# Attention values with the queries on the partitions, the sums of ones beside them, and 32x32 output projections

## The diff under test

- Values: the stationary operand is now a 32-query slice of PT (128x32) and the moving one is `Vm`, widened to 9 columns per head, of which the ninth holds ones; 18 columns go through per matmul, 16 matmuls per window in place of 4 of 128 columns and 8 of 64. The result has queries on the partitions and one sum per head and query.
- Division: VectorE alone, for all pairs, three pairs behind: a reciprocal of 128x16, a multiplication of 128x128. The copies to `raw` and GpSimd's multiplications are gone.
- Each pair's result is transposed back by TensorE (`turn_back`) and copied by ScalarE to `OT`; two of them stand after the values in step 5 and two in step 6, the rest after the loop.
- Output projection: 32x32 tiles with one 32-row weight in place of 128x128 ones with half their rows zero, all of it after the loop.
- Zeros and ones of `Vm` are written by GpSimd (VectorE before); GpSimd clears `pad` of the next layer at the start instead of near the end of the attention.
- One of the last additions to x goes by GpSimd, the others by VectorE.

```diff
-    Vm = [mem.sb(f"Vm{u}", [P, NW, P]) for u in range(NROW)]
-    same_head = mem.sb("same_head", [P, 2, C])
+    Vm = [mem.sb(f"Vm{u}", [P, NW, NQ * 2, 2, HD + 1]) for u in range(NROW)]
     X, mx = ([mem.sb(f"{n}{i}", [P, *size]) for i in range(DEEP)] for n, size in (("X", (2, CH)), ("mx", (4 * NH,))))
     PT = [[mem.sb(f"PT{i}{w}", [P, 4, P]) for w in range(2)] for i in range(2)]
-    inv = [mem.sb(f"inv{i}", [P, 2, TOK]) for i in range(2)]
-    On = mem.sb("On", [P, NW, 2, TOK])
-    raw = [mem.sb(f"raw{i}", [P, 2, P + TOK]) for i in range(2)]
+    inv = [mem.sb(f"inv{i}", [P, 2, 2 * NH]) for i in range(2)]
+    On = mem.sb("On", [P, NPAIR, P])
+    OT = [mem.sb(f"OT{r}", [P, NW // 2, P]) for r in range(NROW)]
...
-    def sums_bank(j, w):
-
...
     def sums_of(j, w):
 
-        return sums_bank(j, w)[:, 2 * P * w:2 * P * (w + 1)].rearrange("p (k q) -> p k q", k=2)
+        bank = flat[0] if (j, w) == (LAST, 1) else O
+        return bank[:, 0:SUMS].rearrange("p (w g e) -> p w g e", w=2, e=HD + 1)
+
+    def part_of(j, w):
+
+        return j if j < LAST or w == 0 else j + 1
...
-        dst = Vm[r][TOK * i:TOK * i + TOK, odd:NW:2, :].rearrange("p w (c i d) -> p w c i d", i=2, d=HD)[:, :, :, i, :]
+        dst = Vm[r][TOK * i:TOK * i + TOK, odd:NW:2, :, i, 0:HD]
...
+        for r in range(NROW):
+            nc.gpsimd.memset(Vm[r][:, :, :, :, :], 0.0).then_inc(s["v_zero"], 1)
+        pool.wait_ge(s["v_zero"], NROW)
+        for r in range(NROW):
+            for i in range(2):
+                nc.gpsimd.memset(Vm[r][TOK * i:TOK * (i + 1), :, :, i, HD:HD + 1], 1.0).then_inc(s["v_ones"], 1)
...
-        def multiply(j):
-            first = 2 * (j % (NW // 2))
...
-        nc.vector.memset(same_head[:, :, :], 0.0).then_inc(s["heads_zero"], 1)
-        dve.wait_ge(s["heads_zero"], 1)
...
-        def divide(j, w, count):
-
...
+        def divide(j, w=None):
+
+            windows = slice(0, 2) if w is None else slice(w, w + 1)
+            dve.wait_ge(s["pv_done"], 2 * j + windows.stop)
+            count = part_of(j, w) + 1
+            sums, inverse = sums_of(j, w)[:, windows], inv[j % 2][:, windows, :]
+            dst = On[:, j, :].rearrange("p (w g d) -> p w g d", w=2, d=HD)[:, windows]
+            nc.vector.reciprocal(inverse.rearrange("p w (g o) -> p w g o", o=1), sums[:, :, :, HD:HD + 1]).then_inc(s["inv_ready"], 1)
             dve.wait_ge(s["inv_ready"], count)
-            if r > 0:
-
...
+            spread = inverse.rearrange("p w (g o) -> p w g o", o=1).broadcast_to([P, windows.stop - windows.start, 2 * NH, HD])
+            nc.vector.tensor_tensor(dst, sums[:, :, :, 0:HD], spread, ALU.mult).then_inc(s["normed"], 1)
+
+        def add_rows(pieces):
+            for dst, src in pieces:
+                nc.vector.tensor_tensor(dst, src, dst, ALU.add).then_inc(s["x_added"], 1)
...
+                divide(j - 3)
         for w in range(2):
             add_bias(LAST, w)
             maximum(LAST, w)
-            divide(LAST - 3 + w, None, LAST - 2 + w)
-        divide(LAST - 1, None, LAST)
+            divide(LAST - 3 + w)
+        divide(LAST - 1)
+        for w in range(2):
+            divide(LAST, w)
         statistics(0, SHIFT, WS, 3, 0)
+        dve.wait_ge(x_loaded, 16)
+        dve.wait_ge(s["proj_done"], 2)
         for w in range(2):
-            divide(LAST, w, LAST + 1 + w)
-        dve.wait_ge(x_loaded, 16)
...
+            add_rows([kept_piece(w)])
+        for w in range(2):
+            dve.wait_ge(s["proj_done"], 3 + w)
+            for half in range(2):
+                add_rows(last_pieces(half, w))
+        statistics(1, RQ - SHIFT, SHIFT, 3, 2 + 2 + 4)
+        statistics(2, 0, SHIFT, 4, 2 + 2 + 4)
...
-        def copy_sums(j):
-            act.wait_ge(s["pv_done"], 2 * j + 2)
-            after(act, s["normed_pool"], j - 1)
-            nc.scalar.activation(raw[j % 2][:, :, :], O[:, :].rearrange("p (w c) -> p w c", w=2)[:, :, 0:P + TOK], ACT.Copy).then_inc(s["o_copied"], 1)
+        def copy_back(r, first, last, turned, part=slice(0, P)):
+            act.wait_ge(s["back"], turned)
+            nc.scalar.activation(OT[r][part, first:last, :], V[part, P * first:P * last].rearrange("p (j q) -> p j q", q=P), ACT.Copy)\
+                .then_inc(s["back_copied"], 1)
+
+        def copy_out(r, half, pairs, done):
+            act.wait_ge(s["proj_done"], done)
+            whole, first = out_bank(r, half)
+            size = TOK >> r
+            dst = copied_out(r, half).rearrange("p (j w q) -> p w j q", w=2, q=size)[:, :, 0:pairs, :]
+            src = whole[:, :, first:first + size * pairs].rearrange("p w (j q) -> p w j q", q=size)
+            nc.scalar.activation(dst, src, ACT.Copy).then_inc(s["out_copied"], 1)
...
         exps(LAST, 0)
+        copy_back(0, 0, NW // 2, NW // 2)
         copy_t(LAST, 0)
-        act.wait_ge(s["proj_done"], 2)
-        nc.scalar.activation(OUT_COPIES[0, 0], V[:, :], ACT.Copy).then_inc(s["out_copied"], 1)
         exps(LAST, 1)
+        copy_out(0, 0, NW // 2, 1)
         copy_t(LAST, 1)
-        act.wait_ge(s["proj_done"], 3)
-        nc.scalar.activation(*(a.rearrange("p (h c) -> p h c", h=2)[:, :, 0:SHIFT * WS * 4] for a in (OUT_COPIES[1, 0], OUT_BANKS[1][0])), ACT.Copy)\
-            .then_inc(s["out_copied"], 1)
+        copy_back(1, 0, KEPT, LAST)
+        copy_out(1, 1, KEPT, 2)
+        for w in range(2):
+            copy_back(1, 3, 4, LAST + 1 + w, slice(TOK * w, TOK * (w + 1)))
...
             r, first = j // (NW // 2), 2 * (j % (NW // 2))
             if j == 0:
                 pe.wait_ge(s["v_act"], len(VALUE_PIECES))
-                pe.wait_ge(s["heads_set"], 4)
             if j == NW // 2:
                 pe.wait_ge(s["v_act"], 2 * len(VALUE_PIECES))
-            if j < LAST - 1:
-                after(pe, s["o_copied"], min(j, len(BY_POOL)))
-                after(pe, s["normed"], j - len(BY_POOL))
-            elif (j, w) == (LAST, 0):
-                normalised(pe, LAST - 1)
+            if first == 0:
+                pe.wait_ge(s["v_ones"], 2 * (r + 1))
+            after(pe, s["normed"], j)
+            pe.wait_ge(s["t_copied"], 2 * j + w + 1)
+            sums = sums_of(j, w)[:, w].rearrange("p g e -> p (g e)")
+            for g in range(4):
+                for b in range(2):
+                    for at in (TOK * b, TOK * b + TOK // 2):
+                        part = slice(at, at + TOK // 2)
+                        last = nc.tensor.matmul(sums[part, 2 * (HD + 1) * g:2 * (HD + 1) * (g + 1)], PT[j % 2][w][:, g, part],
+                                                Vm[r][:, first + w, 2 * g + b, :, :].rearrange("p i e -> p (i e)"), start=True, stop=True)
+            last.then_inc(s["pv_done"], 1)
+
+        def turn_back(j):
+
+            pe.wait_ge(s["normed"], j + 1)
+            if j < NW // 2:
+                pe.wait_ge(s["v_act"], 2 * len(VALUE_PIECES))
             else:
-                pe.wait_ge(s["added"], pieces_through(LAST - 1, None))
-            pe.wait_ge(s["t_copied"], 2 * j + w + 1)
...
+                pe.wait_ge(s["back_copied"], 1)
+            slot = j % (NW // 2)
+            nc.tensor.transpose(V[:, P * slot:P * (slot + 1)], On[:, j, :], ident[:, :]).then_inc(s["back"], 1)
+
+        def turn_back_half(w):
+
+            pe.wait_ge(s["normed"], LAST + 1 + w)
+            pe.wait_ge(s["back_copied"], 2)
+            part = slice(TOK * w, TOK * (w + 1))
+            nc.tensor.matmul(V[part, P * (NW // 2 - 1):CH], On[:, LAST, part], ident[:, :], start=True, stop=True).then_inc(s["back"], 1)
+
+        def project_out(r, pairs, windows, copied):
+
+            pe.wait_ge(s["back_copied"], copied)
+            pe.wait_ge(s["wp_loaded"], 16)
+            pe.wait_ge(s["added"], pieces_through(LAST - 1 + r, r))
+            for half in range(r + 1):
+                if (pairs.start, half, windows.start) == (KEPT, 1, 1):
+                    pe.wait_ge(s["out_copied"], 2)
+                for w in windows:
+                    for p in range(2):
+                        for b in range(2):
+                            rows = slice(TOK * w + C * p, TOK * w + C * (p + 1))
+                            to = C * ((2 * p + b + half) % NQ)
+                            tokens = slice(TOK * b + TOK // 2 * half, TOK * (b + 1) if r == 0 else TOK * b + TOK // 2 * (half + 1))
+                            last = nc.tensor.matmul(columns_of(r, half, pairs, w)[to:to + C, :], wp[rows, :], OT[r][rows, pairs.start:pairs.stop, tokens],
+                                                    start=True, stop=True)
             last.then_inc(s["proj_done"], 1)
 
         for i, windows in enumerate(FRONT):
...
                 project_v(0)
                 pe.wait_ge(s["k_copied"], 1)
                 project(1, range(NW), wq, V, s["q_done"])
-            if j == 4:
-                project_out(0, 0, 2)
-            if j == LAST - 1:
-                project_out(0, 1, 4)
             if j > 0:
                 for w in range(2):
```

(88 more changed lines are left out.)

88 lines of the change are left out of this document (18 added, 70 removed).

## The program it belongs to

```python
def _L0_conv_ref(x, qkv_w, proj_w, proj_b, bias_table):      # DIM=32, NH=4 heads, HD=8, windows of 8x8 = 64 tokens
    x = jnp.roll(x, (-SHIFT, -SHIFT), axis=(2, 3))
    qkv = jnp.einsum('bchw,oc->bohw', x, qkv_w)
    ...
    q, k, v = (qkv[0], qkv[1], qkv[2])
    attn = jnp.einsum('wnqd,wnkd->wnqk', q, k) * SCALE
    attn = attn + bias[None]
    attn = attn.reshape(B, nW, NH, N, N) + mask[None, :, None]
    attn = jax.nn.softmax(attn, axis=-1).reshape(B * nW, NH, N, N)
    out = jnp.einsum('wnqk,wnkd->wnqd', attn, v)
    ...
    out = jnp.einsum('bchw,oc->bohw', out, proj_w) + proj_b[None, :, None, None]
    return jnp.roll(out, (SHIFT, SHIFT), axis=(2, 3))

x = x + _L0_conv_ref(_gn(x), L0_conv_qkv_w, L0_conv_proj_w, L0_conv_proj_b, L0_conv_bias_table)
x = x + _L1_conv_ref(_gn(x), ...)      # three more layers, each behind a normalisation over the whole image
x = x + _L2_conv_ref(_gn(x), ...)
x = x + _L3_conv_ref(_gn(x), ...)
```

## Where the time went without the edit

| | us |
| --- | --- |
| time, median of 3 runs (lowest, highest) | 143.85 (143.79, 143.96) |
| the profiled execution's own time | 143.09 |
| its span, slowest core (all cores) | 141.4 (140.2 to 141.4) |
| busy over the span: TensorE, VectorE, ScalarE, GpSimd | 127.7, 101.5, 72.5, 42.0 |
| 21.0 to 30.0 us: TensorE, VectorE, ScalarE, GpSimd busy of 9.0 | 8.74, 7.51, 8.04, 7.17 |
| 30.0 to 45.3 us: the same, of 15.3 | 13.98, 12.28, 10.58, 11.15 |
| TensorE clock granted in both stretches | 1.00 |
| first values matmul, last one, first matmul of the next layer's normalisation | 21.01, 44.47, 48.88 |

### Profiler output for the unedited kernel

How to read it: one execution, slowest core, us unless ns; L and a number is a source line. 1 busy time by engine, 2 the same in 40 slices (tenths; PEclk the granted TensorE clock), 3 DMA queues, 4 the chain that set the end, 5 groups by cost and what they waited for, 6 DMA issues and landing times.

```text
span 141.4 us, 5775 instructions; the slowest of 8 cores (140.2 to 141.4 us)
## 1 busy us (share of the span) xinstructions
PE 127.7 (90%) x2546; PEld 90.2 (64%) x2546; DVE 101.5 (72%) x225; ACT 72.5 (51%) x157; POOL 42.0 (30%) x51
## 2 busy tenths in 40 slices
PE   5989989999898997999999899999899999999910
PEld 5975747777677993642359656667597577677300
DVE  5777996989678587589398748874777491747863
ACT  4077888986866045441336075758004703499011
POOL 1067999776759300085000000000000000553000
PEclk9999999999999999999999999999999999999975
DMA  4999700000000000000000000000000110605102
GB/s 128 194 302 174 259 14 5 0 5 2 7 5 0 0 5 0 5 0 5 0 0 5 0 0 5 7 5 5 5 0 0 33 42 14 43 6 35 9 0 74
DMA packets 3929, 4.93 MB, mean 35 GB/s; under 512 B 1408, under 2 KB 2880, under 8 KB 3904
## 3 DMA queue, kind: packets, MB, share of 16 engines
q1 hardware_dynamic: 3904, 4.56, 15.6%
HBM read 3.77 MB, written 0.26 MB: 29 GB/s over the span
## 4 chain that ended last, share of the span: by engine, by line
PE 75%; DVE 13%; ACT 4%; issue 4%; POOL 2%; DVEq 0%
PE pair L1540 14%; PE pair L955 10%; PE pair L172 9%; PE pair L671 4%; PE pair L681 4%; PE pair L1183 4%; PE pair L1161 3%; PE pair L724 3%; PE pair L702 3%; PE pair L1152 2%; PE pair L706 2%; PE pair L1556 2%; PE pair L1214 2%; PE pair L946 2%; PE pair L989 2%
## 5 line engine op out<-in xcount | busy, mean ns | idle before, releaser
L1318 POOL TENSOR_TENSOR straight<-column,part_cols 128x512 f32<-128x512 f32 x2 | 2.6, 1287 | 57.2 <-DVE column L1380 55.8
L379 POOL TENSOR_TENSOR X<-X,mx 128x1024 f32<-128x1024 f32 (+1 forms) x10 | 15.6, 1561 | 4.5 <-DVE mx L474 4.5
L955 PE MATMUL pair<-xs,w1s 96*32 96x256 f32 (+1 forms) x216 | 15.9, 451 | 0.3 <-DVE xs L842 0.3
L1115 ACT ACTIVATE z<-pair,bias 128x138 f32<-128x138 f32 x32 | 9.4, 378 | 7.0 <-PE pair L1161 7.0
L955 PEld LDWEIGHTS pair<-xs,w1s 96*32 96x32 f32 x216 | 6.9, 110 | 9.2 <-issue 5.4
L172 PE MATMUL pair<-ident 128*128 128x128 f32 x98 | 12.7, 281 | 0.0
L172 PEld LDWEIGHTS pair<-ident 128*128 128x128 f32 x98 | 11.5, 192 | 1.0 <-issue 0.8
L1540 PE MATMUL pair<-held_yd,w 32*32 32x512 f32 x128 | 11.6, 601 | 0.0
L593 ACT ACTIVATE PT<-pair 128x512 f32<-128x512 f32 x16 | 8.8, 596 | 5.3 <-PE pair L681 5.3
L470 DVE TENSOR_TENSOR X<-pair,table 128x1024 f32<-128x1024 f32 (+1 forms) x10 | 9.9, 989 | 1.3 <-PE pair L671 0.9
L1540 PE MATMUL pair<-held_xyd,w 32*32 32x512 f32 x160 | 10.6, 602 | 0.0
(11 more groups left out here) (193 smaller groups left out, 308.1 us busy)
## 6 DMA issues: line engine op xcount, KB each, us to landing
w3p<-in_w3p SPq DMA_DIRECT2D x1, 544.0 KB, 6.1
w3m<-in_w3m SPq DMA_DIRECT2D x1, 544.0 KB, 6.8
xw<-in_xw SPq DMA_DIRECT2D x2, 256.0 KB, 3.5
x<-in_x SPq DMA_DIRECT2D x1, 512.0 KB, 6.3
masks<-in_masks SPq DMA_DIRECT2D x1, 384.0 KB, 5.8
own<-x SPq DMA_DIRECT2D x8, 32.0 KB, 2.6
own_mask<-head_sig SPq DMA_DIRECT2D x8, 32.0 KB, 3.2
out<-y SPq DMA_DIRECT2D x2, 128.0 KB, 1.8
```

Of the source, the lines that this page charges most:

```text
L379: nc.gpsimd.tensor_tensor(groups(X[j % DEEP], w), groups(X[j % DEEP], w), spread_out(mx[j % DEEP], w), ALU.subtract)\
L955: last = nc.tensor.matmul(acc[half][g][C * b:C * b + C, columns], wts[:, 3 * g + row, :], xs[:, b, rows.start + row:rows.stop + row, :].re ...
L1115: nc.scalar.activation(dst, src, ACT.Prelu, bias=bias, alpha=SLOPE).then_inc(s["z_ready"], 1)
```

## Measured

New time over old: 0.9886, so faster.

The changed kernel takes 141.75 us (median of 4 runs, 141.58 to 142.45) against 143.82 us of the kernel before in runs on the same chip (4 runs, 143.56 to 143.96). The medians are 2.1 us apart. The ratio worked out from the single runs is 0.9886, with a 95% interval of 0.9858 to 0.9913; it is not the quotient of the two medians (0.9856) and stands for 1.6 us (1.3 to 2.0).

A forecast was written before the change was run, and what follows sets the result against it. The prediction took TensorE's own order to bound the kernel through the pairs. Gains of 0.9 us in the pairs, 0.2 us in the tail and 0.3 us at the start summed to 1.4 us: 142.4 us, range 141.2 to 144.1.

The forecast's parts named there:

- The reading at the start: Pairs, before the change: TensorE rests little more than 2 us between 21 and 45 us; largest piece 0.66 us, behind VectorE's lateness.
- The values should cost TensorE what they did: Values and sums per window: 0.22 us each before; the 32 new instructions need at most some 0.44 us.
- Pair 6's transposes 1 us earlier: In the pairs: VectorE's relief brings these transposes about 1 us sooner, 0.1 us given back before the last values.
- The some 0.6 us for the two new steps: VectorE's division per pair: both steps take some 0.6 us, replacing 0.95 us of reciprocal.
- The pairs as a whole, 0.9 us: Up to the last values: about 1 us gained, less about 0.1 us given back, 0.9 us.
- The tail 0.2 us shorter: From the last values to the next normalisation: 0.2 us less, projection and added steps together.
- The extra transposes and copies: Eight transposes back cost about 1.9 us, half in the loop, plus two more ScalarE copies in the last chain.
- The start 0.3 us: Before the first statistics: VectorE's memsets, which ended at 4.11 us, leave the way, gaining 0.3 us.
- The later layers only shift: Layers after the attention: they only shift, with no gain or loss counted.
- The way to the other side: Bank waits of 0.1 us at 16 windows, 0.4 us at the end: 144.5 us; slower by over 0.2% given 0.17.

## Looking back

### Why the prediction was right in time, and which of its steps were not

Forecast were 142.4 us, and faster; measured 141.75. The sum was 1.4 us; 2.1 us came by the medians and 1.6 by the spans of the two profiles. That the forecast came so near is partly luck: the gains it counted in the attention and ahead of it came to 2.9 us in place of 1.4, and a loss in a later layer that it did not count took 1.1 us back. Without that loss the time would have been about 140.9 us, below the stated range of 141.2 to 144.1 (an estimate: 141.75 less the 0.88 us by which the third layer grew on the average of the cores).

Three stretches are used here. The attention is measured from the step in which VectorE puts the first normalisation's statistics together (its aggregate) to the same step of the next layer. Its first part, the pairs, ends where the last matmul group of the values starts; the rest is the tail.

**The main cause.** The attention became 2.6 us shorter (41.85 to 39.27 us on the slowest cores) because two limits of nearly equal length were lowered together: TensorE's own work per pair of windows (values and sums 1.02 to 0.67 us, two projections of 0.87 us that became one row of 0.59 us behind the loop), and a cycle through ScalarE's copy of the sums, VectorE's reciprocal of 0.95 us, bias, maximum, GpSimd's subtraction and the exponential, which in the kernel before took 6.93 us for two pairs. Taken alone in the kernel before, less TensorE work shortened the pairs by 1.09 us and shorter reciprocals by 0.04; together they did so by 1.75 us, and the whole change by 1.86. The kernel with both still had the copy of the sums and GpSimd's multiplication, and had less TensorE work in the loop than the changed one (values of some 0.5 us a pair, no transposes back). So these two reliefs are enough for the gain; what dropping the copy and the multiplication gives by itself was not measured.

**The reading at the start: wrong in two places.** TensorE was said to rest for little more than 2 us between 21 and 45 us; the profile has it busy for 22.72 of these 24.00 us, so it rested for 1.3. And VectorE was said to be late with pair 6's bias because its reciprocal had waited 1.13 us; that reciprocal started at 37.66 us, after pair 6's transposes (37.30). The one ahead of pair 6's bias had waited 0.53 us:

```profile
30.73 0.95 DVE L497 RECIPROCAL inv<-raw 128x128 f32<-128x128 f32 x1 [0.53 <-ACT raw L588]
31.60 1.16 DVE L470 TENSOR_TENSOR X<-pair,table 128x1024 f32<-128x1024 f32 x1
```

**The values should cost TensorE what they did: too high.** The bound of 0.44 us per window was taken from 16 instructions in 0.22 us. Eight instructions of 128 columns took 0.22 us as well, so that stretch went by the columns streamed, 64 each. With 18 columns 64 instructions took 0.67 us, 0.33 us per window: 10.5 ns for a weight load of 128x32 and its matmul. This is the largest mis-sized term, 0.35 us per pair.

**Pair 6's transposes 1 us earlier, because the reciprocal had made VectorE late: too low in the amount, wrong in the cause.** From the first aggregate the transposes came 37.30 - 7.34 = 29.96 us before and 35.46 - 7.00 = 28.46 us after, 1.5 us sooner. But with reciprocals of a quarter of the time alone in the kernel before, TensorE's wait ahead of them stayed at 0.66 us, since ScalarE still had to copy pair 5's transposes first. A wait behind VectorE in a timeline was read as a cause, though a second chain of nearly the same length ran beside it. The forecast also left out that this relief matters only once TensorE's work is lower. The some 0.6 us for the two new steps were the author's estimate; after the change the reciprocal took 0.26 us and the multiplication 0.29.

**The pairs as a whole, 0.9 us: measured 1.86.** Both points above are in it. In the changed kernel the chain of waits from pair 5 on is a shorter cycle (start us, us, engine and line):

```profile
32.59 0.67 PE pair L689 x4
33.28 0.02 ACT PT L600
33.30 0.47 issue
33.77 0.59 ACT PT L600
34.36 1.05 ACT X L582
35.41 0.04 issue
35.46 0.67 PE pair L689 x4
```

Transposes, two copies to PT (the first of them mostly listed as issue), exponential, transposes again: 35.46 - 32.59 = 2.87 us per pair. TensorE waits there, by up to 0.68 us, so work taken off it should change nothing in these steps, though no run took any off. With two matmuls of about 0.7 us together put ahead of the transposes of each of pairs 2 to 7, the values of pairs 1, 2, 3 and 4 fell behind by a further 0.7, 0.7, 0.7 and 0.4 us, and the later ones by next to nothing.

**The tail 0.2 us shorter: 0.72.** Shorter reciprocals account for 0.35 us (measured twice in the kernel before, by themselves and with less TensorE work). The other 0.37 us stands between that kernel and the changed one, which has the 32x32 projections. The last ones were to take well under 1 us in place of 1.94; they stand in the chain as two rows of 0.58 and 0.62 us: from the last values to the matmuls that only keep TensorE busy it takes 44.05 - 41.84 = 2.21 us, with large projections and short reciprocals it was 44.89 - 42.20 = 2.69. The extra transposes and copies were paid and still left a gain. The whole difference is not taken apart further.

**The start 0.3 us: right.** The first aggregate came at 7.00 instead of 7.34 us, over all cores on average 0.4 us sooner.

**"The later layers only shift": wrong.** The third layer became 1.1 us longer on the slowest core, and 0.9 us on the average of the eight. It took back most of what the other terms had been under-estimated by: 0.34 + 2.58 us gained, 1.12 given back. In both kernels TensorE stops there without a semaphore, at places that lie 125 or 126 weight loads apart counted from the start of the program. Counted against a core of the kernel before that did not stop there, they cost up to 0.6 us each before; after, 0.6 to 1.1 us on five cores at load 1468 and 0.5 to 1.0 us on all eight at load 1719. On the average of the cores that is 0.3 us before and 1.2 after, which is the whole growth of the layer. When 56 loads were added at the start of the changed kernel, the stops did not move with the program; the large ones appeared at load 1970 of the same grid. And each stop ends with a transfer: the profile has a queue that brings instructions in packets of 16 KB, and in the traces of all nine kernels that were run, all 58 stops of more than 0.11 us at these places ended 1.25 to 1.62 us after the transfer of the packet that belongs to the place. At load 1468 of the changed kernel that transfer ended at 82.66 to 83.31 us on the five cores that stopped and at 81.46 to 81.66 us on the three that did not. One such packet stands for 256 instructions of TensorE, by the 512 counted between the stops at loads 1468 and 1719 and the two packets that came for them. So TensorE waited for late blocks of its own instructions. Why the transfers came later on some cores, and on more of them after the change, stays open.

**The way to the other side** (TensorE waiting for the division before it writes the bank of sums again, 0.1 us at each window) did not show: the profile puts two waits, 1.2 us in all, of the values' weight loads down to VectorE's multiplication, but ahead of the longer one (0.77 us, up to 41.81 us) that multiplication had ended at 41.02 us and ScalarE's copy to PT only at 41.70, and the chain of waits of the attention has no row of it. Nor did the 0.4 us at the end for two more crossings between engines: the tail became shorter. The real danger was another: with TensorE's work lowered and the reciprocals left long, the wait ahead of pair 6's transposes grew to 2.15 us, the granted clock fell from 1.00 to 0.50 on six of the eight cores, and the kernel took 144.95 us against 143.46 of before.

### What to carry to other kernels

When several engines work in a ring, look for a second cycle of nearly the length of the first, and add it up instruction by instruction over as many steps as it spans, before counting what one engine is relieved of: here 1.09 and 0.04 us alone were 1.75 us together. Check, too, that a wait named as a cause lies ahead of what it is to explain. A bound for small matmuls that is read from larger ones is only a bound; find out what limited those. And watch what lies behind: here work taken off TensorE turned into a wait of 2.15 us, behind which the granted clock fell from 1.00 to 0.50 on six of eight cores, and with 187 more pairs of weight load and matmul ahead of it a layer that nobody touched took 1.12 us longer on the slowest core.

### What the runs showed of the hardware that was not expected

- Instructions can come late: TensorE stopped for up to 1.3 us in the middle of equal matmuls, and went on 1.25 to 1.62 us after a 16 KB transfer of the instruction queue had ended.
- Small matmuls are cheap: 64 pairs of a 128x32 weight load and a matmul of 18 columns, over four groups of columns, in 0.67 us.
- After a wait of 2.15 us on TensorE the granted clock stayed at 1.00 on some cores and fell to 0.50 on others with the same instructions; behind 1.52 us it fell on two of eight, and behind 1.70 us on one, 9 us later. In the changed kernel, whose waits there are at most 0.7 us, it fell on none. With two more matmuls ahead of each pair's transposes in the changed kernel it fell on one core at 48.3 us without such a wait, which stays unexplained. Why it fell on some cores and not on others, the runs do not say.
- A reciprocal of 128x128 took 0.95 us and one of 128x16 0.25 us on VectorE, while a multiplication of twice as many elements as the former took 0.42 us: from these numbers a further column of the reciprocal cost some 6 ns and one of the multiplication 1.6 at most (an estimate), and repeating a sum over 8 channels before dividing is dear.
